# Copying the turned query rows and maxima out of PSUM on ScalarE instead of VectorE

## What was changed

The function `evacuate_qm` moves from VectorE's program to ScalarE's, with the same waits, source and destination. The 32 QM entries leave VectorE's list, whose other entries keep their order, and are put at places in ScalarE's list, whose other entries keep theirs. The lists of TensorE and GpSimd are as they were. Of the two lists the diff shows the beginning.

```diff
@@ SCALAR_ORDER @@
-    VS.2.1 XE.3.0 EX.0.4 EX.0.1 EX.0.0 VS.2.0 EX.0.3 EX.0.2 EX.0.9 EX.0.5 EX.0.6 OE.0.0 EX.0.14 EX.0.7 EX.0.8
-    KE.2.0 OE.0.1 EX.0.12 EX.0.13 EX.0.19 EX.0.10 EX.0.11 KE.2.1 QE.2.0 OE.0.2 EX.0.16 EX.0.15 EX.0.18 EX.0.17
-    EX.1.0 EX.1.1 EX.1.4 OE.0.3 EX.1.3 EX.1.2 HE.0.0 EX.1.6 EX.1.5 EX.1.9 OE.1.0 EX.1.14 EX.1.8 EX.1.7 VS.3.0
-    EX.1.10 EX.1.11 X2.0.0 QE.2.1 VS.3.1 EX.1.13 EX.1.12 OE.1.1 LX.0.0 GS.0.3 GS.0.2 GS.0.1 GS.0.0 OE.1.2
-    EX.1.15 EX.1.16 EX.1.19 EX.1.18 EX.1.17 KE.3.0 OE.1.3 QE.3.0 HE.1.0 XE.4.0 EX.2.0 EX.2.1 EX.2.4 QE.3.1
...
+    VS.2.1 QM.0.0 XE.3.0 EX.0.4 EX.0.1 EX.0.0 VS.2.0 EX.0.3 QM.0.1 EX.0.2 EX.0.9 EX.0.5 EX.0.6 OE.0.0 QM.0.2
+    EX.0.14 EX.0.7 EX.0.8 KE.2.0 OE.0.1 QM.0.3 EX.0.12 EX.0.13 EX.0.19 EX.0.10 EX.0.11 KE.2.1 QE.2.0 OE.0.2
+    EX.0.16 QM.1.0 EX.0.15 EX.0.18 EX.0.17 EX.1.0 EX.1.1 EX.1.4 OE.0.3 EX.1.3 QM.1.1 EX.1.2 HE.0.0 EX.1.6 QM.1.2
+    EX.1.5 EX.1.9 OE.1.0 EX.1.14 EX.1.8 EX.1.7 VS.3.0 EX.1.10 EX.1.11 X2.0.0 QE.2.1 VS.3.1 EX.1.13 EX.1.12
+    OE.1.1 LX.0.0 GS.0.3 GS.0.2 QM.1.3 GS.0.1 GS.0.0 OE.1.2 EX.1.15 EX.1.16 EX.1.19 EX.1.18 EX.1.17 KE.3.0
...
@@ VECTOR_ORDER @@
-    MX.0.11 MX.0.2 MX.0.13 MX.0.5 MX.0.0 MX.0.8 MX.0.16 MX.0.14 PT.0.0 MX.0.10 QM.0.0 MX.0.18 QK.2.1 PT.0.1
-    MX.0.12 QM.0.1 QK.2.0 MX.1.5 MX.0.15 MX.0.17 MX.0.23 PT.0.2 MX.0.19 MX.1.11 S1.4.0 QM.0.2 MX.1.0 DV.0.0
-    MX.0.22 MX.1.4 MX.1.3 MX.0.21 MX.0.20 PT.0.3 MX.1.1 MX.1.2 QM.0.3 DV.0.1 MX.1.12 MX.1.17 MX.1.23 MX.1.14
...
+    MX.0.11 MX.0.2 MX.0.13 MX.0.5 MX.0.0 MX.0.8 MX.0.16 MX.0.14 PT.0.0 MX.0.10 MX.0.18 QK.2.1 PT.0.1 MX.0.12
+    QK.2.0 MX.1.5 MX.0.15 MX.0.17 MX.0.23 PT.0.2 MX.0.19 MX.1.11 S1.4.0 MX.1.0 DV.0.0 MX.0.22 MX.1.4 MX.1.3
+    MX.0.21 MX.0.20 PT.0.3 MX.1.1 MX.1.2 DV.0.1 MX.1.12 MX.1.17 MX.1.23 MX.1.14 MX.1.18 MX.1.13 PT.1.0 MX.1.16
...
@@ -916,6 +916,13 @@
                 wait_earlier(act, m_scores, after("M", pb, max_units(pg, 2)))
                 copy(qst[:, key_place(b, 2 * h)].rearrange("p g t -> p (g t)"), one(PLACE["TQ", b, h]).bitcast(BF16)).then_inc(qst_ready, 1)
 
+            def evacuate_qm(b, g):
+                act.wait_ge(qm_turned, nth("TM", b, g))
+
+                pb, pg = (b, g - 2) if g >= 2 else (b - 1, g + 2)
+                wait_earlier(act, scores_ready, after("E", pb, exp_units(pg)))
+                copy(qmst[:, g % 2, :], one(PLACE["TM", b, g])[:, 0:T // 2].bitcast(BF16)).then_inc(qmst_ready, 1)
+
             def exps(b, n):
                 g, (unit, heads) = n // NX, EPARTS[n % NX]
                 e = g * NUE + unit
@@ -987,6 +994,8 @@
                     evacuate_k(b, n)
                 elif kind == "QE":
                     evacuate_q(b, n)
+                elif kind == "QM":
+                    evacuate_qm(b, n)
                 elif kind == "EX":
                     exps(b, n)
                 elif kind == "OE":
@@ -1081,13 +1090,6 @@
                 link(dve.tensor_tensor(negmax[:, g, 1], negmax[:, g, 0], high_half(negmax[:, g, 0]), ALU.subtract))
                 dve.tensor_copy(dst[:, :, :, 0:2].rearrange("p i r k -> p k i r"), high_half(negmax[:, g]))
                 dve.tensor_tensor(dst[:, :, :, 2], negmax[:, g, 1], high_half(negmax[:, g, 1]), ALU.subtract).then_inc(m_parts, 1)
-
-            def evacuate_qm(b, g):
-                dve.wait_ge(qm_turned, nth("TM", b, g))
-
-                pb, pg = (b, g - 2) if g >= 2 else (b - 1, g + 2)
-                wait_earlier(dve, scores_ready, after("E", pb, exp_units(pg)))
-                dve.tensor_copy(qmst[:, g % 2, :], one(PLACE["TM", b, g])[:, 0:T // 2].bitcast(BF16)).then_inc(qmst_ready, 1)
 
             def normalize(b, g):
 
@@ -1303,8 +1305,6 @@
                     take_maxima(b, n)
                 elif kind == "PT":
                     split_maxima(b, n)
-                elif kind == "QM":
-                    evacuate_qm(b, n)
                 elif kind == "DV":
                     normalize(b, n)
                 elif kind == "RS":
```

More of the change, by code:

```diff
@@ L163 @@
-    GB.1.12 GB.1.14 GS.7.3 GB.1.15 RE.7.0 GB.1.16 GS.7.0 GB.1.17 GB.1.18 RE.7.2 RE.7.1 RE.7.3 GB.1.19 GB.1.20
-    GB.1.22 GB.1.21 GB.2.0 GB.2.1 GB.2.2 GB.2.3 GB.2.4 GB.2.5 GB.2.6 GB.2.7 GB.2.8 GB.2.9 GB.2.10 GB.2.11
-    GB.2.12 GB.2.13 GB.2.14
+    VS.2.1 QM.0.0 XE.3.0 EX.0.4 EX.0.1 EX.0.0 VS.2.0 EX.0.3 QM.0.1 EX.0.2 EX.0.9 EX.0.5 EX.0.6 OE.0.0 QM.0.2
+    EX.0.14 EX.0.7 EX.0.8 KE.2.0 OE.0.1 QM.0.3 EX.0.12 EX.0.13 EX.0.19 EX.0.10 EX.0.11 KE.2.1 QE.2.0 OE.0.2
+    EX.0.16 QM.1.0 EX.0.15 EX.0.18 EX.0.17 EX.1.0 EX.1.1 EX.1.4 OE.0.3 EX.1.3 QM.1.1 EX.1.2 HE.0.0 EX.1.6 QM.1.2
@@ new lines @@
+    EX.1.5 EX.1.9 OE.1.0 EX.1.14 EX.1.8 EX.1.7 VS.3.0 EX.1.10 EX.1.11 X2.0.0 QE.2.1 VS.3.1 EX.1.13 EX.1.12
+    OE.1.1 LX.0.0 GS.0.3 GS.0.2 QM.1.3 GS.0.1 GS.0.0 OE.1.2 EX.1.15 EX.1.16 EX.1.19 EX.1.18 EX.1.17 KE.3.0
+    QM.2.0 OE.1.3 QE.3.0 HE.1.0 XE.4.0 EX.2.0 EX.2.1 QM.2.1 EX.2.4 QE.3.1 EX.2.9 KE.3.1 EX.2.3 EX.2.2 VS.4.0
+    X2.1.0 LX.1.0 GS.1.3 GS.1.2 GS.1.1 GS.1.0 EX.2.6 VS.4.1 EX.2.5 OE.2.0 EX.2.7 EX.2.8 KE.4.0 KE.4.1 QM.2.2
+    QM.2.3 OE.2.1 EX.2.14 EX.2.11 EX.2.10 EX.2.19 EX.2.16 EX.2.15 XE.5.0 EX.2.17 EX.2.18 EX.2.12 EX.2.13 OE.2.3
@@ new lines @@
+    QM.3.0 OE.2.2 EX.3.1 EX.3.0 HE.2.0 QE.4.0 QE.4.1 EX.3.4 EX.3.2 QM.3.1 EX.3.3 EX.3.9 VS.5.0 EX.3.5 EX.3.6
+    X2.2.0 QM.3.2 LX.2.0 GS.2.0 GS.2.1 GS.2.3 GS.2.2 OE.3.0 EX.3.8 EX.3.7 EX.3.10 EX.3.11 EX.3.12 EX.3.13 QM.3.3
+    OE.3.1 EX.3.19 EX.3.14 EX.3.17 QM.4.0 VS.5.1 EX.3.18 OE.3.2 EX.3.15 EX.3.16 EX.4.4 EX.4.1 EX.4.0 KE.5.0
+    OE.3.3 EX.4.2 EX.4.3 QM.4.1 QM.4.2 HE.3.0 EX.4.6 EX.4.5 EX.4.9 QE.5.1 QE.5.0 OE.4.0 EX.4.11 EX.4.10 XE.6.0
+    EX.4.7 EX.4.8 X2.3.0 EX.4.14 LX.3.0 KE.5.1 QM.4.3 GS.3.0 GS.3.2 GS.3.3 OE.4.1 GS.3.1 EX.4.18 EX.4.17 EX.4.19
@@ new lines @@
+    VS.6.1 EX.4.16 EX.4.15 EX.4.12 EX.4.13 OE.4.3 QM.5.0 OE.4.2 EX.5.0 VS.6.0 EX.5.1 EX.5.3 QM.5.1 EX.5.2 HE.4.0
+    EX.5.9 XE.7.0 EX.5.8 EX.5.7 VS.7.1 EX.5.4 QE.6.0 KE.6.0 EX.5.6 EX.5.5 KE.6.1 X2.4.0 VS.7.0 QM.5.2 QE.6.1
+    LX.4.0 GS.4.3 OE.5.0 GS.4.2 GS.4.1 GS.4.0 OE.5.1 EX.5.10 EX.5.11 EX.5.14 QM.5.3 EX.5.19 EX.5.12 EX.5.13
+    KE.7.0 QE.7.0 KE.7.1 EX.5.15 EX.5.16 EX.5.17 EX.5.18 OE.5.2 QM.6.0 OE.5.3 EX.6.2 EX.6.3 EX.6.4 HE.5.0 EX.6.0
+    EX.6.1 QE.7.1 GB.0.0 GB.0.2 GB.0.1 QM.6.1 OE.6.0 GB.0.3 X2.5.0 EX.6.7 EX.6.8 LX.5.0 GS.5.1 GB.0.4 GB.0.5
@@ new lines @@
+    GS.5.0 GB.0.6 GS.5.3 GB.0.7 GB.0.8 GB.0.10 GB.0.9 GB.0.11 EX.6.9 EX.6.6 EX.6.5 GB.0.12 QM.6.2 GS.5.2 QM.6.3
+    GB.0.13 OE.6.1 EX.6.10 EX.6.11 EX.6.15 EX.6.19 EX.6.16 GB.0.14 GB.0.15 GB.0.16 GB.0.17 EX.6.17 EX.6.18
+    GB.0.18 GB.0.19 GB.0.20 GB.0.21 EX.6.14 EX.6.13 EX.6.12 GB.0.22 GB.0.23 OE.6.2 GB.0.24 GB.0.25 OE.6.3 QM.7.0
+    GB.0.27 GB.0.26 GB.0.28 EX.7.1 EX.7.0 HE.6.0 EX.7.4 GB.0.29 GB.0.31 GB.0.30 GB.0.32 GB.0.33 EX.7.2 EX.7.3
+    X2.6.0 GB.0.34 QM.7.1 LX.6.0 EX.7.5 EX.7.6 GB.0.35 GS.6.3 GB.0.36 OE.7.0 GB.0.37 EX.7.8 EX.7.7 EX.7.9
@@ new lines @@
+    GB.0.38 GB.0.39 GB.0.40 GB.0.41 GS.6.0 GB.0.42 GS.6.2 QM.7.3 GB.0.43 GB.0.44 GB.0.45 OE.7.1 GB.0.46 EX.7.15
+    EX.7.16 EX.7.17 EX.7.18 GB.1.0 GB.1.1 QM.7.2 EX.7.19 EX.7.14 EX.7.13 EX.7.12 EX.7.10 EX.7.11 GB.1.2 OE.7.3
+    GS.6.1 GB.1.4 GB.1.3 GB.1.5 OE.7.2 HE.7.0 GB.1.6 GB.1.8 GB.1.7 GB.1.9 X2.7.0 GB.1.10 LX.7.0 GB.1.11 GS.7.1
+    GS.7.2 GB.1.13 GB.1.12 GB.1.14 GS.7.3 GB.1.15 RE.7.0 GB.1.16 GS.7.0 GB.1.17 GB.1.18 RE.7.2 RE.7.1 RE.7.3
+    GB.1.19 GB.1.20 GB.1.22 GB.1.21 GB.2.0 GB.2.1 GB.2.2 GB.2.3 GB.2.4 GB.2.5 GB.2.6 GB.2.7 GB.2.8 GB.2.9
@@ L166 @@
+    GB.2.10 GB.2.11 GB.2.12 GB.2.13 GB.2.14
 """
@@ L169 @@
     S1.1.0 QK.0.1 QK.0.0 BE.0.0 SK.0.0 S1.2.0 QK.1.0 QK.1.1 S1.3.0 MX.0.6 MX.0.9 MX.0.1 MX.0.4 MX.0.3 MX.0.7
-    MX.0.11 MX.0.2 MX.0.13 MX.0.5 MX.0.0 MX.0.8 MX.0.16 MX.0.14 PT.0.0 MX.0.10 QM.0.0 MX.0.18 QK.2.1 PT.0.1
-    MX.0.12 QM.0.1 QK.2.0 MX.1.5 MX.0.15 MX.0.17 MX.0.23 PT.0.2 MX.0.19 MX.1.11 S1.4.0 QM.0.2 MX.1.0 DV.0.0
-    MX.0.22 MX.1.4 MX.1.3 MX.0.21 MX.0.20 PT.0.3 MX.1.1 MX.1.2 QM.0.3 DV.0.1 MX.1.12 MX.1.17 MX.1.23 MX.1.14
-    MX.1.18 MX.1.13 PT.1.0 MX.1.16 QM.1.0 DV.0.2 MX.1.6 MX.1.9 MX.1.15 MX.1.8 PT.1.2 MX.1.10 MX.1.7 PT.1.1
@@ new lines @@
+    QK.2.0 MX.1.5 MX.0.15 MX.0.17 MX.0.23 PT.0.2 MX.0.19 MX.1.11 S1.4.0 MX.1.0 DV.0.0 MX.0.22 MX.1.4 MX.1.3
+    MX.0.21 MX.0.20 PT.0.3 MX.1.1 MX.1.2 DV.0.1 MX.1.12 MX.1.17 MX.1.23 MX.1.14 MX.1.18 MX.1.13 PT.1.0 MX.1.16
+    DV.0.2 MX.1.6 MX.1.9 MX.1.15 MX.1.8 PT.1.2 MX.1.10 MX.1.7 PT.1.1 DV.0.3 MX.1.20 MX.1.22 RS.0.0 S2.0.0 MX.2.4
+    MX.1.19 MX.1.21 PT.1.3 MX.2.1 DV.1.0 QK.3.0 MX.2.11 MX.2.0 QK.3.1 S1.5.0 MX.2.5 LG.0.0 MX.2.2 MX.2.3 MX.2.17
+    PT.2.0 RT.0.0 MX.2.6 RC.0.0 MX.2.8 SA.0.0 MX.2.7 DV.1.2 DV.1.1 MX.2.9 DV.1.3 MX.2.13 MX.2.10 PT.2.1 RS.1.0
@@ new lines @@
+    S2.1.0 MX.3.5 MX.3.11 MX.2.16 MX.2.12 MX.2.23 MX.2.14 MX.2.18 MX.2.22 LG.1.0 QK.4.0 MX.2.20 MX.2.19 RT.1.0
+    QK.4.1 MX.2.21 MX.3.2 RC.1.0 PT.2.3 MX.2.15 SA.1.0 PT.2.2 MX.3.0 MX.3.1 MX.3.3 DV.2.0 S1.6.0 MX.3.12 MX.3.4
+    MX.3.14 DV.2.1 MX.3.17 MX.3.13 MX.3.16 MX.3.23 PT.3.0 MX.3.15 MX.3.19 MX.3.10 MX.3.7 MX.3.6 MX.3.8 MX.3.18
```

(22 more changed lines are left out.)

## The computation

```python
q3 = (x @ wq).reshape(b, t, h, 3).transpose(0, 2, 1, 3)
k3 = (x @ wk).reshape(b, t, h, 3).transpose(0, 2, 1, 3)
v = (x @ wv).reshape(b, t, h, hd).transpose(0, 2, 1, 3)
scores = einsum('bhtd,bhsd->bhts', q3, k3) * scale + q_on_dir[..., :, None] * k_on_dir[..., None, :]
scores = where(causal, scores, -inf)
attn = softmax(scores, axis=-1)              # the row maximum is subtracted
out = einsum('bhts,bhsd->bhtd', attn, v).transpose(0, 2, 1, 3).reshape(b, t, c)
x = x + out @ wo                             # then: x + shared and routed experts of layernorm(x)
```

## The kernel as it stood

| what | value |
| --- | --- |
| time, median of 3 runs | 597.27 us (596.37 to 597.45) |
| the profiled execution, its own time | 598.93 us |
| span of its trace | 597.1 us |
| TensorE busy | 550.8 us, 92% |
| VectorE busy | 433.7 us, 73% |
| ScalarE busy | 389.9 us, 65% |
| GpSimd busy | 333.9 us, 56% |
| TensorE, VectorE, ScalarE busy of the 60 us from 100 us | 59.1, 53.2, 42.0 us |
| the same from 160 us | 55.9, 53.9, 40.1 us |
| the same from 220 us | 58.5, 49.5, 45.0 us |
| the same from 280 us | 57.0, 45.3, 42.4 us |
| the same from 340 us | 58.7, 28.7, 43.5 us |
| mean granted clock of TensorE | 0.994 |

### One profiled run, no edit

The page is one execution under the profiler, slowest core; times in us unless marked ns, Lnnn a source line. Parts: engine busy times, 40 slices in busy tenths (PEclk is TensorE's granted clock), DMA queues, the critical chain, the costliest instruction groups (busy, mean ns, idle before and its releaser), DMA issues.

```text
span 597.1 us, 15942 instructions
## 1 busy us (share of the span) xinstructions
PE 550.8 (92%) x5318; PEld 420.3 (70%) x5318; DVE 433.7 (73%) x1147; ACT 389.9 (65%) x687; POOL 333.9 (56%) x434
## 2 busy tenths in 40 slices
PE   3788999999999999999899999999999999899987
PEld 2555556676565656666568887968877769789987
DVE  6699887899989987799984762534744435747888
ACT  5346677676746678847568768857695974554432
POOL 7844746659648777698856010350434377575353
PEclk9799999999999999999999999999999999999999
DMA  6232855000240640711055787877769767898893
GB/s 179 52 101 89 258 182 182 10 19 25 67 132 10 194 98 13 161 22 47 31 181 189 227 267 236 274 236 238 225 199 288 238 188 261 260 318 269 274 318 107
DMA packets 62430, 99.49 MB, mean 167 GB/s; under 512 B 9020, under 2 KB 47840, under 8 KB 61920
## 3 DMA queue, kind: packets, MB, share of 16 engines
q1 hardware_dynamic: 58512, 90.62, 49.4%
q0 software_dynamic: 3840, 7.87, 4.1%
HBM read 83.37 MB, written 31.80 MB: 193 GB/s over the span
## 4 chain that ended last, share of the span: by engine, by line
PE 58%; DVE 13%; issue 7%; DMA 7%; ACT 6%; SPq 5%; POOL 3%; DVEq 0%; POOLq 0%; ACTq 0%
PE banks L1433 10%; PE banks L1520 8%; PE banks L1392 7%; PE banks L1512 7%; PE banks L1343 7%; DVE negmax L1072 5%; DMA xblk<-xs 4%; PE banks L1490 4%; PE banks L1495 3%; ACT probs L930 3%; PE banks L1394 3%; PE banks L1414 2%; PE banks L1362 2%; PE banks L1406 1%; SPq L626 1%
## 5 line engine op out<-in xcount | busy, mean ns | idle before, releaser
L1072 DVE TENSOR_REDUCE negmax<-banks 128x2 f32<-128x768 f32 (+3 forms) x192 | 193.1, 1038 | 36.0 <-PE banks L1394 35.5
L930 ACT ACTIVATE probs<-banks 128x1024 f32<-128x1024 f32 x160 | 154.7, 1025 | 27.7 <-PE banks L1414 20.5
L796 POOL TENSOR_SCALAR_AFFINE_SELECT probs<-probs 128x512 f32<-128x512 f32 x128 | 82.0, 641 | 144.5 <-ACT probs L930 138.5
L968 ACT ACTIVATE hblk<-banks,wcur 128x128 f32<-128x128 f32 x340 | 95.1, 382 | 64.6 <-PE banks L1512 61.2
L1392 PE MATMUL banks<-kpad,qst 128*128 128x256 bf16 (+3 forms) x512 | 114.5, 300 | 6.2 <-DVE negmax L1072 2.7
L1394 PE MATMUL banks<-future,identb 128*128 128x128 bf16 x512 | 95.2, 219 | 0.0
L1512 PE MATMUL banks<-xblkT,wcur 128*128 128x128 f32 x680 | 90.0, 278 | 5.2 <-issue 2.4
L1520 PE MATMUL banks<-wcur,hblk 128*128 128x128 f32 x680 | 90.1, 278 | 0.7 <-ACT hblk L968 0.7
L1512 PEld LDWEIGHTS banks<-xblkT,wcur 128*128 128x128 f32 x680 | 81.9, 192 | 11.2 <-issue 5.6
L1520 PEld LDWEIGHTS banks<-wcur,hblk 128*128 128x128 f32 x680 | 82.1, 192 | 4.4 <-issue 3.5
L822 POOL DMA_INDIRECT xs<-x2n,row x64 | 64.1, 1002 | 36.6 <-issue 28.7
(11 more groups left out here) (156 smaller groups left out, 824.3 us busy)
## 6 DMA issues: line engine op xcount, KB each, us to landing
wcur<-wtab SPq DMA_DIRECT2D x85, 578.0 KB, 5.3
xs<-in_L_attn_x SPq DMA_DIRECT2D x8, 1188.0 KB, 8.2
xblk<-xs SPq DMA_DIRECT2D x85, 64.0 KB
ys<-yblk SPq DMA_DIRECT2D x34, 128.0 KB, 4.6
kpad<-kst SPq DMA_DIRECT2D x64, 64.0 KB, 2.1
xs<-in_L_attn_x SPq DMA_DIRECT2D x8, 505.0 KB, 4.6
acc<-in_L_attn_x SPq DMA_DIRECT2D x8, 256.0 KB, 5.5
wtab<-in_L_ffn_Wproj SPq DMA_DIRECT2D x4, 512.0 KB
```

The costliest lines, as they stand in the source:

```text
L796: pool.affine_select(out=v, in_=v, compare_op=ALU.is_ge, fill=0.0, base=0, pattern=[[0, R], [1, P]], channel_multiplier=-1).then_inc(maske ...
L930: nc.scalar.activation(probs[:, g % 2, heads[0]:heads[-1] + 1, at:at + P * sum(EUNITS[unit])], src, ACT.Exp).then_inc(exp_done, 1)
L968: ins = nc.scalar.activation(hblk[:, k % 3, q, :], one(PLACE["HB", g, s])[:, P * q:P * q + P], ACT.Gelu_apprx_tanh, bias=wcur[:, k % NW, 2 ...
L1072: dve.tensor_reduce(negmax[:, g, 0, tiles - 1, heads[0]:heads[-1] + 1], unit_view(PLACE["M", b, n], tiles), AX.X, ALU.max, negate=True).th ...
```

## Forecast, written ahead of the run

TensorE was taken as the limit from about 40 to 475 us. The terms, -3.1 us for VectorE, +1.2 us for ScalarE and +1.0 us for late copies, summed to -0.9 us, 596.4 us; 596.0 us was predicted, between 590 and 604.

## Measured

Change in run time: +0.7%.

The changed kernel takes 600.38 us (median; 598.44 to 604.17), the kernel before 597.02 us beside it (595.95 to 598.81). The ratio is 1.007, with a 95% interval of 1.0052 to 1.0087: 3.1 to 5.2 us slower. The profiled execution took 601.25 us, with a span of 599.5 us.

A forecast was written before the change was run, and what follows sets the result against it.

The forecast's parts named there:

- TensorE as the limit: From about 40 to 475 us TensorE bounds the kernel; its idle time between 100 and 400 us is 10.8 us in all.
- The gain on VectorE: Attention stage: 24 us less copying and waiting on VectorE, times its 13% of the chain, gives 3.1 us back.
- The loss on ScalarE: Attention stage: 32 copies add 19 us to ScalarE, times its 6% of the chain, costing 1.2 us.
- late copies: Copies wait behind a 1.026 us exponential in two or three tight places, perhaps 0.5 us each, 1 us in all.
- The size of a copy: Each copy on ScalarE costs about 0.6 us, from the nearest row, the 128x512 float copy at 0.604 us.
- no further table load comes: On ScalarE no new load of a function table is expected, since copies already stand among the exponentials.
- The way to the other side: A third of the 32 copies come 0.6 us late, TensorE loses 6.6 us, VectorE's gain is unused: 603.9 us; slower overall 0.35.

## Review

### Why the prediction was wrong

**The main cause.** The change makes the kernel 0.7% slower (0.52% to 0.87%) because the 32 copies put 19 us more work on ScalarE, in the one order in which its exponentials and GELUs also stand, and TensorE, in a fixed order of its own, waits for the banks and results of those. The work alone shows it: the kernel before with 32 idle copies of 0.627 us at the same places of ScalarE's list, VectorE unchanged and nothing waiting for them, took 600.95 us against 597.25 us (ratio 1.0054, 1.003 to 1.0077), a loss that the intervals don't tell from the change's. From 40 to 300 us TensorE's waits for ScalarE rose from 4.2 us to 6.6 us with the change and to 6.9 us with the idle copies.

**What bounds the kernel.** The prediction took TensorE as the limit, with little idle time to win. That held. The total of TensorE's idle time says little about the loss, though: in the changed kernel it is 0.45 us larger (245.0 us busy of 260 from 40 to 300 us, against 245.5 us before), while two traces of the changed program differ by 2.4 us in it (245.0 and 242.6 us busy). The starts of the same instruction in both traces say more: by 304 us the same work is 1.3 us later (1.6 us by two further traces of the kernel before).

**The gain on VectorE: a term that the times don't show.** The prediction multiplied 24 us (13.2 us of copies and 10.6 us of waiting in front of them) by VectorE's 13% of the chain and got 3.1 us. The chain's share is time on one path, not a rate at which removed work comes back. Most of the freed time went into waiting: from 40 to 300 us the copies had taken 9.8 us on VectorE, and its idle time ahead of the maxima, in which it waits for TensorE's scores, rose from 14.9 to 20.9 us. Part of it did reach TensorE: its waits for VectorE fell from 7.2 to 5.2 us in that stretch, and from 40 to 64 us the same work took 0.68 us less. The timed runs show no gain: the change and the load alone took 600.38 and 600.95 us, with ratios of 1.0070 and 1.0054, and by their intervals the relief of VectorE is worth at most about 0.8 us (an estimate from the two intervals), not 3.1 us. Why so little of the 2 us of waits is seen at the end is not known. The Trainium skill, in "Perfetto Trace Analysis", section Optimizing Scalar/DVE Operations, says that moving work to ScalarE may make sense if VectorE is saturated. Here VectorE was busy for 230.5 of those 260 us and still stood 14.9 us ahead of its maxima waiting for TensorE, and moving the copies made the kernel slower.

**The loss on ScalarE: the step that turned the sign.** The same product gave 19 us x 6% = 1.2 us, with another 1.0 us for late copies. The size of a copy was right (0.597 us), and so was that no further table load comes: there are 36 loads of 1283 ns in both traces. The Trainium skill, in "ScalarE: Activation LUTs", section What ACT_TABLE_LOAD costs, gives that load as about 1283 ns and the trace agrees. But the load alone cost 3.2 us (1.8 to 4.6, by the ratio), more than twice the 1.2 us. The 1.0 us for late copies did not come: TensorE waited 1.4 us for copies, 0.4 us less than before. What the share of the chain left out is that a copy delays all that stands behind it. One place shows how: a copy ahead of a table load and three GELUs stood 0.54 us waiting for its turn, took 0.60 us, moved the GELUs by 1.13 us, and TensorE waited 0.81 us for the bank of one of them. There the changed kernel fell 0.88 us further behind. With that one copy moved three entries down, behind those GELUs, the step went to 0.00, and the kernel took 599.01 us (ratio 1.0037, 1.0008 to 1.0067), which is not clear of the change's own interval. From 64 to 100 us the change lost another 0.72 us.

**The way to the other side.** It was said that the time would end at 603.9 us if a third of the copies came late and TensorE waited for them. The sign was right and the mechanism wrong: TensorE waited for the copies themselves for 1.4 us, less than the 1.8 us before. What grew was its waiting for the exponentials and GELUs behind them.

**The time and the direction.** 596.0 us was forecast, 0.4 us under the sum of 596.4 us without a reason for it, with 0.42 for faster and 0.35 for slower; 600.38 us was measured, inside the range of 590 to 604 us, and slower. The range held although both of its main terms were off.

**What was ruled out.** In the trace of the changed kernel TensorE has a hole of 2.29 us near the end (1.25 us before) with 3.4 us of half clock behind it, which looks like the cause. With the hole's wait for VectorE removed, which left a wait of 1.01 us for a DMA, the changed kernel still took 600.91 us, and with idle matmuls filling the hole 600.5 us, though half clock then took 2.4 us on average. The time at half clock, worked out as twice (1 - granted clock) times the time, averages 7.6 us in the changed kernel's timed runs and 5.6 us in those of the kernel before; across the runs of either kernel one us more of it goes with 0.2 to 0.3 us more time, so about half a us of the loss goes with the clock, as an estimate.

**What stays open.** Of the loss of 3.1 to 5.2 us, 1.3 to 1.6 us is located, between 40 and 304 us. The rest was not located; behind that point two traces of one program differ by 3.1 us. Moving the copies of batches 0 to 5 alone gave 0.22% (-0.03% to 0.47%), those of 6 and 7 alone -0.08% (-0.33% to 0.18%). Together that is less than the whole change's 0.70% (0.52% to 0.87%), so the parts don't simply add, and which batches carry the cost is not shown.
